# Residual loads, output stores and weight sums reassigned to other engines and other places

## The edit

SyncE is left with the loads of W alone. The xt loads are cut into quarters of C (128 x 512, 256 KB) and issued by GpSimd, which also does the residual by quarters. The stores are issued by ScalarE, between its tanh operations. On VectorE the sums S6 and D12 of the next pair move from behind M7 to behind M4, and S7 and D21 from behind M1 to behind M6; both steps of M5 now wait ahead for two quarters.

```diff
@@ -147,7 +147,11 @@
 
     sA5, sA2, sA1 = part(early, 0, 16), part(early, 16, 16), part(late, 0, 16)
 
-    C = [[part(early, 32 + 4 * o, 4, F32) for o in range(2)], [part(late, 40 + 4 * o, 4, F32) for o in range(2)]]
+    CT = [[part(early, 32 + 4 * o, 4, F32) for o in range(2)], [part(late, 40 + 4 * o, 4, F32) for o in range(2)]]
+
+    def C(j, q):
+        return CT[j % 2][q[1]][:, 512 * q[0]:512 * (q[0] + 1)]
+
     srow, brow = part(early, 40, 4, F32), part(early, 44, 4, F32)
     slot = {}
     for i, n in enumerate(["B22", "B12", "B11", "B21", "S6", "S7"]):
@@ -198,9 +202,11 @@
     s_row = sem("s_row")
     s_rc = sem("s_rc")
     s_bc = sem("s_bc")
-    s_xt = [[sem(f"s_xt{p}{o}") for o in range(2)] for p in range(2)]
-    s_so = [[sem(f"s_so{p}{o}") for o in range(2)] for p in range(2)]
-    s_bs = sem("s_bs")
+
+    QUARTERS = [(0, 1), (0, 0), (1, 1), (1, 0)]
+    s_xt = {(p, q): sem(f"s_xt{p}{q[0]}{q[1]}") for p in range(2) for q in QUARTERS}
+    s_so = {(p, q): sem(f"s_so{p}{q[0]}{q[1]}") for p in range(2) for q in QUARTERS}
+    s_bs = {q: sem(f"s_bs{q[0]}{q[1]}") for q in QUARTERS}
     s_sa = sem("s_sa")
     s_wc = sem("s_wc")
     s_mm = sem("s_mm")
@@ -302,52 +308,14 @@
             w += 1
         sync.dma_start(bcol[:, :], bc_h[:, :]).then_inc(s_bc, 16)
 
-        def load_xt(j, o):
-            p = j % 2
-            if j == 0:
-                sync.wait_ge(s_tr, NCH * NT)
-            elif j == 1:
-                for i in range(NRB):
-                    sync.wait_ge(s_y[i], 16 * (NG // NRB))
-            else:
-                sync.wait_ge(s_so[p][o], 32 * (j // 2))
-            sync.dma_start(C[p][o], xt_h[256 * j + 128 * o:256 * j + 128 * (o + 1), :]).then_inc(s_xt[p][o], 16)
-
-        def store(j, i, o, read):
-            sync.wait_ge(s_rd, READS * j + read)
-            sync.dma_start(yt_h[256 * j + 128 * o:256 * j + 128 * (o + 1), 512 * i:512 * (i + 1)],
-                           C[j % 2][o][:, 512 * i:512 * (i + 1)]).then_inc(s_so[j % 2][o], 16)
-
-        for _ in range(4):
+        while w < W0 + 8 * NP:
             load_w(w)
             w += 1
-        load_xt(0, 0)
-        load_xt(0, 1)
-        for _ in range(4):
-            load_w(w)
-            w += 1
-        for j in range(NP):
-            last = j == NP - 1
-            for i in range(8):
-                if i == 2 and j > 0:
-                    store(j - 1, 0, 0, 11)
-                    store(j - 1, 1, 1, 12)
-                if i == 6:
-                    if not last:
-                        load_xt(j + 1, 0)
-                        load_xt(j + 1, 1)
-                    store(j, 0, 1, 3)
-                if not last:
-                    load_w(w)
-                    w += 1
-            store(j, 1, 0, 7)
-        store(NP - 1, 0, 0, 11)
-        store(NP - 1, 1, 1, 12)
         for i in range(NRB):
             sync.wait_ge(s_y[i], 16 * (NG // NRB))
         for p in range(2):
-            for o in range(2):
-                sync.wait_ge(s_so[p][o], 32 * (NP // 2))
+            for q in QUARTERS:
+                sync.wait_ge(s_so[p, q], 16 * (NP // 2))
 
     @block.gpsimd
     def _(gpsimd):
@@ -380,23 +348,52 @@
         for i in range(EVICTED):
             serve(i)
         normalize(NT - 1)
-        def residual(j):
-
-            for o in (1, 0):
-                c = C[j % 2][o]
-                gpsimd.wait_ge(s_xt[j % 2][o], 16 * (j // 2 + 1))
-                gpsimd.tensor_tensor(c, c, srow, ALU.mult)
-                gpsimd.drain()
-                gpsimd.tensor_tensor(c, c, brow, ALU.add).then_inc(s_bs, 1)
+        def load_xt(j, q):
+
+            if j == 0:
+                gpsimd.wait_ge(s_tr, NCH * NT)
+            elif j == 1:
+                for i in range(NRB):
+                    gpsimd.wait_ge(s_y[i], 16 * (NG // NRB))
+            else:
+                gpsimd.wait_ge(s_so[j % 2, q], 16 * (j // 2))
+            r = 256 * j + 128 * q[1]
+            gpsimd.dma_start(C(j, q), xt_h[r:r + 128, 512 * q[0]:512 * (q[0] + 1)]).then_inc(s_xt[j % 2, q], 16)
+
+        def residual(j, q):
+
+            c, cols = C(j, q), slice(512 * q[0], 512 * (q[0] + 1))
+            gpsimd.wait_ge(s_xt[j % 2, q], 16 * (j // 2 + 1))
+            gpsimd.tensor_tensor(c, c, srow[:, cols], ALU.mult)
+            gpsimd.drain()
+            gpsimd.tensor_tensor(c, c, brow[:, cols], ALU.add).then_inc(s_bs[q], 1)
 
         for i in range(EVICTED, NT):
             serve(i)
+        for q in QUARTERS:
+            load_xt(0, q)
         gpsimd.wait_ge(s_rc, 4)
-        residual(0)
+        for q in QUARTERS:
+            residual(0, q)
         for i in range(NT, NG):
             serve(i)
-        for j in range(1, NP):
-            residual(j)
+        for q in QUARTERS:
+            load_xt(1, q)
+        for q in QUARTERS:
+            residual(1, q)
+        for j in range(NP):
+            if 1 <= j < NP - 1:
+                residual(j + 1, (1, 0))
+                load_xt(j + 1, (0, 0))
+                load_xt(j + 1, (1, 1))
+            if j < NP - 2:
+                load_xt(j + 2, (0, 1))
+            if 1 <= j < NP - 1:
+                residual(j + 1, (0, 0))
+                residual(j + 1, (1, 1))
+            if j < NP - 2:
+                load_xt(j + 2, (1, 0))
+                residual(j + 2, (0, 1))
 
     @block.vector
     def _(vector):
@@ -508,7 +505,7 @@
             vector.wait_ge(s_mm, nth_product[j, m])
             bank = acc[pbank[j, m]][:, :]
             for i, o, sign, bias in ops:
-                c = C[j % 2][o][:, 512 * i:512 * (i + 1)]
+                c = C(j, (i, o))
                 vector.drain()
                 if bias:
                     vector.scalar_tensor_tensor(c, bank, bcol[:, 2 * j + o:2 * j + o + 1], c,
@@ -562,11 +559,11 @@
         vector.drain().then_inc(s_sa, 1)
         vector.wait_ge(s_bc, 16)
         for j in range(NP):
-            vector.wait_ge(s_bs, 2 * j + 1)
-            take(j, "M5", [(0, 1, 1, False)])
-            vector.wait_ge(s_bs, 2 * j + 2)
-            take(j, "M5", [(0, 0, -1, False)])
+            vector.wait_ge(s_bs[0, 1], j + 1)
+            vector.wait_ge(s_bs[0, 0], j + 1)
+            take(j, "M5", [(0, 1, 1, False), (0, 0, -1, False)])
             sums(j, ["S1"])
+            vector.wait_ge(s_bs[1, 1], j + 1)
             take(j, "M3", [(0, 1, 1, True), (1, 1, 1, False)])
             if j == 0:
 
@@ -574,15 +571,16 @@
                 for i in range(4):
                     add_tile(i, tiles(sA1), quarter(0, 0), quarter(1, 1), ALU.add)
                 vector.drain().then_inc(s_sa, 1)
+            vector.wait_ge(s_bs[1, 0], j + 1)
             take(j, "M4", [(1, 0, 1, False), (0, 0, 1, False)])
+            if j + 1 < NP:
+                sums(j + 1, ["S6", "D12"])
             take(j, "M2", [(1, 0, 1, True), (1, 1, -1, False)])
             take(j, "M6", [(1, 1, 1, True)])
-            take(j, "M7", [(0, 0, 1, True)])
-            if j + 1 < NP:
-                sums(j + 1, ["S6", "D12"])
-            take(j, "M1", [(0, 0, 1, False), (1, 1, 1, False)])
             if j + 1 < NP:
                 sums(j + 1, ["S7", "D21"])
+            take(j, "M7", [(0, 0, 1, True)])
+            take(j, "M1", [(0, 0, 1, False), (1, 1, 1, False)])
 
     @block.scalar
     def _(scalar):
@@ -631,19 +629,34 @@
                 copy_rows((24, 28).index(w))
             tanh_piece(w)
             w += 1
-        for j in range(NP):
+        def store(j, q, read):
+            scalar.wait_ge(s_rd, READS * j + read)
+            r = 256 * j + 128 * q[1]
+            scalar.dma_start(yt_h[r:r + 128, 512 * q[0]:512 * (q[0] + 1)], C(j, q)).then_inc(s_so[j % 2, q], 16)
+
+        for j in range(NP + 1):
             if j == 0:
                 scalar.wait_ge(s_grp, last_of[0] + 1)
             elif j == 1:
                 scalar.wait_ge(s_grp, NG)
-            else:
+            elif j < NP:
                 scalar.wait_ge(s_mm, len(PRODUCTS) * (j - 1))
             for b in BLOCKS:
-                for k in range(2):
-                    scalar.wait_ge(s_w[w % RING], 16 * (w // RING + 1))
-                    scalar.activation(slot[b, j % 2][:, k * PW:(k + 1) * PW], wr[w % RING][:, :],
-                                      AF.Tanh, bias=0.0, scale=kk[:, :]).then_inc(s_wt, 1)
-                    w += 1
+                if j < NP:
+                    for k in range(2):
+                        scalar.wait_ge(s_w[w % RING], 16 * (w // RING + 1))
+                        scalar.activation(slot[b, j % 2][:, k * PW:(k + 1) * PW], wr[w % RING][:, :],
+                                          AF.Tanh, bias=0.0, scale=kk[:, :]).then_inc(s_wt, 1)
+                        w += 1
+                if b == "B22" and j >= 2:
+                    store(j - 2, (0, 0), 11)
+                    store(j - 2, (1, 1), 12)
+                if b == "B11" and j >= 1:
+                    store(j - 1, (0, 1), 3)
+                if b == "B21" and j >= 1:
```

(4 more changed lines are left out.)

## The computation

```python
def _L0_attn_ref(x):            # x: (1, 8192, 4096), so each softmax runs over one entry and is 1
    ...
    return x + jnp.transpose(msg, (1, 2, 0))      # = 2x
def _L0_ffn_ref(x, weight, bias, kk, aa):
    w_b = aa * jnp.tanh(kk * weight)              # 4096 x 4096
    y = jnp.einsum('bsi,oi->bso', x, w_b)
    return y + bias
x = x + _L0_attn_ref(_layernorm(x))
x = x + _L0_ffn_ref(_layernorm(x), weight, bias, kk, aa)
```

## The kernel as it stood

| | |
|---|---|
| time, median of 3 runs | 501.91 us (500.76 to 508.76) |
| the profiled execution | 503.85 us |
| its span, slowest core (5); fastest core (3) | 502.3 us; 483.3 us |
| PE busy / DVE / ACT / POOL | 438.6 / 349.2 / 197.6 / 172.2 us |
| VectorE sums, one tensor_tensor of 128x2048 bf16 (L504), mean | 2082 ns into early, 2015 ns into late |
| DMA issued by SyncE: W piece, xt half, yt quarter; us to landing | 8.9; 11.2 to 11.3; 3.2 to 4.4 |
| granted TensorE clock, mean over the cores' spans | 0.961 to 0.976 |

### One profiled run, no edit

The page is one execution under the profiler, slowest core; times in us unless marked ns, Lnnn a source line. Parts: engine busy times, 40 slices in busy tenths (PEclk is TensorE's granted clock), DMA queues, the critical chain, the costliest instruction groups (busy, mean ns, idle before and its releaser), DMA issues.

```text
span 502.3 us, 6888 instructions; the slowest of 8 cores (483.3 to 502.3 us)
## 1 busy us (share of the span) xinstructions
PE 438.6 (87%) x2184; PEld 205.2 (41%) x2184; DVE 349.2 (70%) x474; ACT 197.6 (39%) x181; POOL 172.2 (34%) x96
## 2 busy tenths in 40 slices
PE   0666779869999899979898999898999999899996
PEld 0633334434444344434343444343444444344442
DVE  2776666789531988985949494949586867777682
ACT  0487757576465022133332424243423333333200
POOL 0111112234103711624536443517250808170800
PEclk9967999999999999999999999999999999999999
DMA  6999999978999545869897959596939695939211
GB/s 135 314 297 305 310 317 301 324 232 218 260 276 306 194 141 180 236 199 306 181 309 197 317 145 306 178 317 197 292 137 297 209 286 213 303 158 302 117 66 62
DMA packets 37124, 118.47 MB, mean 236 GB/s; under 512 B 4832, under 2 KB 4832, under 8 KB 37088
## 3 DMA queue, kind: packets, MB, share of 16 engines
q1 hardware_dynamic: 34416, 110.65, 71.0%
q0 software_dynamic: 2240, 7.34, 5.1%
q10 hardware_dynamic: 432, 0.03, 0.1%
HBM read 101.23 MB, written 16.78 MB: 235 GB/s over the span
## 4 chain that ended last, share of the span: by engine, by line
PE 35%; DVEq 21%; DMA 20%; DVE 15%; issue 5%; ACT 3%; SPq 1%; POOL 0%; ACTq 0%; POOLq 0%
PE acc L712 33%; DVEq L500 10%; DMA wr<-wpieces 10%; DMA early<-x 9%; DVEq L512 6%; DVE early L504 3%; DVE late L504 3%; DVEq L467 2%; DVE stats L421 1%; DVE early L517 1%; PE acc L663 1%; ACT late L594 1%; DVE late L517 1%; DMA late<-x 1%; SPq L274 1%
## 5 line engine op out<-in xcount | busy, mean ns | idle before, releaser
L644 ACT ACTIVATE late<-wr,kk_sb 128x1024 bf16<-128x1024 f32 x48 | 54.5, 1147 | 121.4 <-DMA wr<-wpieces 93.2
L712 PE MATMUL acc<-h2T,early 128*128 128x512 bf16 x384 | 87.3, 384 | 8.5 <-DVE early L504 8.5
L712 PE MATMUL acc<-h2T,late 128*128 128x512 bf16 x384 | 85.8, 379 | 10.1 <-DVE late L504 10.1
L644 ACT ACTIVATE early<-wr,kk_sb 128x1024 bf16<-128x1024 f32 x48 | 54.9, 1148 | 93.5 <-DMA wr<-wpieces 88.1
L504 DVE TENSOR_TENSOR early<-early 128x2048 bf16<-128x2048 bf16 x30 | 62.5, 2082 | 19.5 <-ACT early L644 17.6
L692 PE MATMUL acc<-early,h2T 128*128 128x512 bf16 x256 | 63.7, 395 | 8.6 <-ACT early L594 8.5
L388 POOL TENSOR_TENSOR early<-early 128x1024 f32<-128x1024 f32 x12 | 33.2, 2766 | 99.4 <-DMA early<-xt 99.4
L504 DVE TENSOR_TENSOR late<-late 128x2048 bf16<-128x2048 bf16 x30 | 60.5, 2015 | 1.7
L388 POOL TENSOR_TENSOR late<-late,early 128x1024 f32<-128x1024 f32 x12 | 33.5, 2795 | 81.3 <-DMA late<-xt 81.3
L712 PEld LDWEIGHTS acc<-h2T,early 128*128 128x128 bf16 x384 | 37.5, 99 | 56.6 <-issue 13.9
L712 PEld LDWEIGHTS acc<-h2T,late 128*128 128x128 bf16 x384 | 36.9, 98 | 57.5 <-issue 14.6
(11 more groups left out here) (54 smaller groups left out, 434.6 us busy)
## 6 DMA issues: line engine op xcount, KB each, us to landing
wr<-wpieces SPq DMA_DIRECT2D x128, 512.0 KB, 8.9
early<-x SPq DMA_DIRECT2D x24, 512.0 KB, 13.4
early<-xt SPq DMA_DIRECT2D x12, 512.0 KB, 11.3
late<-xt SPq DMA_DIRECT2D x12, 512.0 KB, 11.2
yt<-early SPq DMA_DIRECT2D x24, 256.0 KB, 4.4
yt<-late SPq DMA_DIRECT2D x24, 256.0 KB, 3.2
h2T<-x SPq DMA_DIRECT2D x8, 512.0 KB, 19.9
y<-late POOLq DMA_DIRECT2D x16, 256.0 KB, 4.7
```

The source lines that it names most:

```text
L644: scalar.activation(slot[b, j % 2][:, k * PW:(k + 1) * PW], wr[w % RING][:, :], AF.Tanh, bias=0.0, scale=kk[:, :]).then_inc(s_wt, 1)
L712: mm = tensor.matmul(acc[pbank[j, m]][:, :], slot[b, j % 2][:, k * 128:(k + 1) * 128], a[:, :, k * 128:(k + 1) * 128], start=(k == 0), sto ...
```

## A guess before measuring

The prediction took TensorE, waiting for VectorE's sums, to bound the pairs. Eleven pairs times 1.8 us gave 20 us, less 4 us for late sums and busier memory: 486 us expected, range 477 to 497.

## Timing with the edit

Change in run time: -3.1%.

The kernel after takes 486.59 us (median of 4 runs, 484.29 to 488.38) against 502.51 us (4 runs): ratio 0.969, with a 95% interval of 0.963 to 0.976. The same file in a later series of runs gave 482.72 against 501.01 us, ratio 0.966 (0.952 to 0.979). A few of the runs behind the medians of this document fell into a slower state of the chip (557.0 us for one of four with the new order of the sums alone, with the granted clock at 0.80 to 0.83 on one die); the ratios are formed without them.

The account below looks back on a forecast made before the run.

Parts of the forecast that it names:

- TensorE bounds the pairs, and what it waits for is D21: Pair stage: TensorE waits for VectorE's sums, 18.6 us on the slowest core; 2.0 us a pair lost before M4.
- to form D12 about three products earlier and D21 about two: VectorE's order: 7 to 10 us of lead against waits of at most 2.5 us, so the pauses should go.
- The strongest case on the other side: Late W pieces make S7 and D21 delay VectorE and next pair 1 to 2 us; about 515 us; slower by over 2%: 0.07.
- the tanh should finish early enough: ScalarE's tanh in the pairs: SyncE no longer holds W loads behind stores and residual loads; no size given.
- the added issues lie in idle time: ScalarE and GpSimd: the issues added to them fall in their idle time; no size given.
- about 260 GB/s are to be had: Memory in the pairs: 6 MB at 24.2 us a pair need about 260 GB/s, which core 3 already moves.
- eleven pairs at 1.8 us, less 4 us for losses: Whole pair stage: 20 us gained, less 4 us for sums still late and a busier memory.

## Review

### Why the number was right and the reason was not

**The main cause.** A pair of output blocks is seven products (M5, M3, M4, M2, M6, M7, M1), which VectorE adds up in its evictions, and the next pair's products need four weight sums, S6, D12, S7 and D21. The kernel before lost its time because GpSimd scaled and shifted the residual just when VectorE formed these four sums at a pair's end. A sum takes 1.23 us alone and up to 3.35 us beside GpSimd, 1.94 us on the mean; in one pair the four took 10.3 us where TensorE's schedule leaves about 7.9, and TensorE then stood idle 2.5 us before M4. They took more than 7.9 us in 67 of 88 cases (11 pairs on 8 cores). With all but 8 of the 1,024 residual columns left out, and everything else as before, a sum took 1.27 us, TensorE's waits for the sums fell from 18.6 to 0.4 us on the worst core, and the time was 480.7 us against 498.7. Moving the residual alone (quarters, issued by GpSimd), with the old order and the stores where they were, kept its arithmetic whole and brought 481.1 us against 501.0, all that the full change brings; the four sums then took more than 7.9 us in 5 cases of 88. What made the change faster is that the residual's arithmetic comes in smaller pieces, and less of it falls on these four sums. Earlier weights are not the cause: within the pairs of the kernel before no sum waited for a tanh, on any core. Which of the two parts of that move does it, the quarters or the issue by GpSimd, was not separated.

**TensorE bounds the pairs, and what it waits for is D21: right in the main.** Of the 18.6 us on the slowest core 14.0 stood before M4, for D21, and 4.6 before M3, for D12. The waits fell from 18.6 to 2.7 us on the slowest core, a pair takes 24.17 us where it took 26.2, and on that core the time from the first matmul of the pairs to the last fell from 312.7 to 293.3 us.

**The step that failed: to form D12 about three products earlier and D21 about two, and to expect the pauses to go for that reason.** The forecast put the gain on the new order of the sums. That order alone made the kernel slower by 3.9% (517.6 against 498.7 us), and without it the split queues gave 484.2 us. The forecast read that D21 stood behind M1's eviction and took the place for the cause; the durations in the same timeline, 5.10 us for two sums that take 2.53 when GpSimd is idle, were the cause. To form a sum earlier also needs its operand earlier: in the new order S7 stands before the evictions of M7 and M1, and it waits for the last tanh of its pair, which came 25 us after the buffers for it were free. That the forecast of 486 us was met by 486.6 is luck in this: the same change also moved the residual, a term that the forecast did not have.

**The strongest case on the other side: a true mechanism, given to the wrong kernel.** It said that W pieces as late as before would hold up VectorE and, through the evictions, the next pair, at 1 to 2 us a pair and about 515 us. With the new order and the old queues this happened, at 517.6 us: store, loads of W behind it, tanh, sums, evictions and again the store closed into a loop of 24 to 29 us a turn, and in the pairs of core 0 the sums waited 68 us for the tanh. The long sums beside GpSimd had their part in it: in the longest turn seen they took 11.2 us for 4.9 alone. In the full change the loads of W stand behind no store, and in the pairs no sum waits for a tanh, but for 0.2 us on one core.

**With the loads of W no longer held back in SyncE's stream the tanh should finish early enough: it held.** The eighth and last tanh of a pair ends 16.9 us after its buffers came free on the mean, not 23.9, and 21.5 us in the pair of core 5 where it was 25. Part of the wait went elsewhere: ScalarE's stream now holds the stores, and the tanh behind them waits for VectorE, which waits for GpSimd's residual (35.2 + 17.1 us on core 5). GpSimd in turn is held by its own loads: the `drain` between the multiplication and the addition of a quarter lasts until the loads that GpSimd issued before it have landed. These engines have slack, so nearly nothing of it reaches TensorE. The largest wait left stands behind such a drain: on core 5 a load landed at 252.28, the addition started at 252.53, the eviction behind it at 254.02 after 15.8 us of idle time, and TensorE waited 0.75 us at 258.07 and 1.33 us at 270.16.

**That the added issues lie in idle time, and that about 260 GB/s are to be had: right for TensorE.** GpSimd and ScalarE wait more, but TensorE hardly does. The same 118.47 MB moved at a mean of 244 GB/s in place of 236. The Trainium skill, DMA: Bandwidth & Descriptors, Issuing engines are not separate DMA queues, says that transfers begun by several engines share the same 16 DMA engines and that spreading them only saves the time to issue. The trace agrees that no bandwidth came of it (0.74 of the DMA time at 247 GB/s on core 3, 0.75 at 259 before). What the spreading changed here is the order of waits: in SyncE's stream of the kernel before a load stood behind stores and their waits, and loads issued elsewhere let a computation fall at another time.

**The size.** The forecast's eleven pairs at 1.8 us, less 4 us for losses, gave 16 us; the median fell by 15.9 us. The parts were not those: on core 5 the pairs gave 19.4 us and began 3.0 us later. That scatter remains: the start of the pairs ranged over 8 us among the cores, before and after, and it now decides which core is the slowest.

### What to carry to other kernels

When a short operation sits late on the path, compare its duration there with its duration elsewhere in the same trace before its place is blamed: here 5.1 us against 2.5 for the same two sums said that the neighbour was to be moved, not the sums. Before work is put ahead of evictions or stores, follow the whole ring (store, load behind it in the same stream, operand, sum, eviction), since an order that gives TensorE a lead on paper may close the ring and set its own period. Look also at what a `drain` waits for once its engine issues loads. Removing one suspected neighbour in one run and each half of a change in another costs little, and here it showed the credited half to be a loss by itself.

### What the runs showed of the hardware

- A tensor_tensor of 128x2048 bf16 takes 1.23 us on VectorE; beside GpSimd's tensor_tensor of 128x1024 f32 the longest took 3.35 us in the kernel before and 3.42 in any trace, and GpSimd's own went from 2.35 to 3.35 us, 3.42 at most. Both engines lose. The Trainium skill, SBUF — State Buffer, Who interferes with whom, says that a VectorE instruction with two SBUF inputs contends with a GpSimd instruction that reads SBUF, and calls the shared ports an exclusive lock. If each operation holds them for its whole length, a sum waits at most for one whole GpSimd operation, 1.23 + 2.35 = 3.58 us (an estimate), and the traces, with 3.42 us at most, agree. No run here shows what is held, only the durations.
- Cutting the GpSimd operations to 128x512 (1.27 us alone) went with a sum at 1.72 us on the mean in place of 1.94, though GpSimd worked through the same elements. They also fell on other sums (S1 went from 1.23 to 1.77 us), so the size alone was not tested.
- GpSimd's `drain` waits for the loads that GpSimd has issued. In the kernel after, none of the 400 drains of the eight cores ended before a load issued ahead of it had landed, and 147 drains between a multiplication and its addition ended 0.08 to 0.87 us behind such a landing. Those 147 ended later than their multiplications by 57 us a core in all. In the kernel before, where SyncE issues the loads of the residual, no drain between them waited so. No run without the drain was made.
- A pause of TensorE can cost more than itself. On core 5 of the kernel before the pairs took 22.8 us more than without any pause, for 18.6 us of waits for sums. Of the 4.2 us between, 16 times 0.16 are only in the counting: a matmul is recorded at 0.38 us where the next starts 0.22 behind it, so a wait is counted from 0.16 us too late. The other 1.7 us are one slow product: behind the 2.48 us wait, in the 5.3 us from 350.34 on, the granted clock was 0.68, and the product took 5.30 us in place of 3.62, its matmuls in part 0.43 us apart, the 1.2 GHz level instead of 2.4. With the new order alone, on core 0, it was 33.4 us over for 25.2, with three slow products. Not every pause brings it: in the traces of this case slow products followed 29 waits of 2.0 to 5.3 us, while other waits of up to 3.5 us passed without one.
